# Windowed cross-attention: the output projection one step later in the order of TensorE

### Which function is being tuned?

```python
q = split(rmsnorm(x_tokens, gamma_q) @ Wq.T)
kn = rmsnorm(ctx, gamma_kv)
k, v = split(kn @ Wk.T), split(kn @ Wv.T)
mask = (jnp.abs(ctx_pos - ctx_index_per_token[:, :, None]) <= 1)[:, None]
scores = jnp.einsum('bhqd,bhkd->bhqk', q, k) / math.sqrt(hd)
w = jnp.where(mask, jnp.square(jax.nn.relu(scores)), 0.0)
denom = jnp.maximum(w.sum(-1, keepdims=True), EPS_DEN)
out = jnp.einsum('bhqk,bhkd->bhqd', w / denom, v)
return x_tokens + out.transpose(0, 2, 1, 3).reshape(B, T, D) @ Wo.T
```

### What was edited?

From step 5 on (`LATER`) TensorE takes the output of pair g - 3 behind the values of step g, ahead of the query; until then it is that of pair g - 2, behind the query. Step 4 takes none. ScalarE, GpSimd and VectorE take their work of these steps in another order.

```diff
+LATER = 5
 # POOL
-                for g in range(NP):
-                    if g + 2 < NP:
-                        columns_low(g + 2)
-                    if g == NP - 1:
-                        weigh_prior(0).then_inc(prior_wv, 1)
-                        weigh_prior(1).then_inc(pair_wv, 1)
-                    elif g >= 1:
+                for g in range(LATER):
+                    columns_low(g + 2)
+                    if g >= 1:
                         weigh(g - 1)
                     if g >= 3:
                         residual(g - 3)
+                for g in range(LATER, NP - 1):
+                    weigh(g - 1)
+                    residual(g - 3)
+                    if g + 2 < NP:
+                        columns_low(g + 2)
+                weigh_prior(0).then_inc(prior_wv, 1)
+                weigh_prior(1).then_inc(pair_wv, 1)
+                residual(NP - 4)
                 weigh_last()
                 residual(NP - 3)
 # ACT
+                for g in range(LATER, NP):
+                    values_copy(g, 0)
+                    if g + 2 < NP:
+                        columns_high(g + 2)
+                    attention_high(g - 2)
                     if g + 1 < NP:
                         values_copy(g, 1)
+                    square_tokens(g, 0)
+                    square_tokens(g, 1)
+                    if g == LATER + 1:
+                        context_high(len(GROUPS) - 1)
+                    copy_out(g - 3)
                     if g % 2 == 1 and g // 2 + 1 < B:
                         make_onehot(g // 2 + 1)
-                    if g % 2 == 0 and 2 <= g // 2 + 1 < B:
+                    if g % 2 == 0 and g // 2 + 1 < B:
                         spread_columns(g // 2 + 1)
                     if g + 1 < NP:
                         query_copy(g + 1)
-                    square_tokens(g, 1)
+                    rectify(g)
                     u = made_in(g)
                     if u is not None:
                         kv_high(u)
-                        if u + 1 < len(GROUPS):
-                            context_high(u + 1)
-                    rectify(g)
 # DVE
                 for g in range(3, NP - 1):
                     product(g, 0)
-                    weights(g - 1)
+                    u = made_in(g - 1)
+                    if g >= LATER and u is not None:
+                        rows_low(u)
+                    sums(g - 1)
+                    bound(g - 1)
+                    invert(g - 1)
+                    if g == LATER + 1:
+                        two_low(len(GROUPS) - 1)
+                    normalize(g - 1)
                     product(g, 1)
                     attention_low(g - 2)
                     reduce(g)
-                    u = made_in(g)
-                    if u is not None:
-                        context_step(u)
 # PE
                     keys(g, 1)
                     values(g, 1)
+                    if g >= LATER:
+                        project_out(g - 3)
                     if g % 2 == 1 and g // 2 + 1 < B:
                         spread(g // 2 + 1)
                     if g + 1 < NP:
                         query(g + 1)
                     u = made_in(g)
                     if u is not None:
                         kv_project(u)
-                    if g < NP - 1:
+                    if g < LATER - 1:
                         project_out(g - 2)
```

More of the change, by code:

```diff
@@ L896, in near @@
                 rectify(2)
-                for g in range(3, NP):
+                for g in range(3, LATER):
                     copy_out(g - 3)
@@ L904, in near @@
                     attention_high(g - 2)
+                    values_copy(g, 1)
+                    if g % 2 == 1:
+                        make_onehot(g // 2 + 1)
+                    else:
+                        spread_columns(g // 2 + 1)
+                    query_copy(g + 1)
+                    square_tokens(g, 1)
+                    rectify(g)
+                    u = made_in(g)
+                    if u is not None:
+                        kv_high(u)
+                for g in range(LATER, NP):
[3 more added lines that the diff above has]
+                    attention_high(g - 2)
                     if g + 1 < NP:
                         values_copy(g, 1)
+                    square_tokens(g, 0)
+                    square_tokens(g, 1)
+                    if g == LATER + 1:
+                        context_high(len(GROUPS) - 1)
+                    copy_out(g - 3)
                     if g % 2 == 1 and g // 2 + 1 < B:
                         make_onehot(g // 2 + 1)
-                    if g % 2 == 0 and 2 <= g // 2 + 1 < B:
+                    if g % 2 == 0 and g // 2 + 1 < B:
                         spread_columns(g // 2 + 1)
```

### What did one profiled run look like?

How to read it: one execution, slowest core, us unless ns; L and a number is a source line. 1 busy time by engine, 2 the same in 40 slices (tenths; PEclk the granted TensorE clock), 3 DMA queues, 4 the chain that set the end, 5 groups by cost and what they waited for, 6 DMA issues and landing times.

```text
span 124.2 us, 2776 instructions
## 1 busy us (share of the span) xinstructions
PE 117.3 (94%) x906; PEld 112.2 (90%) x906; DVE 101.4 (82%) x188; ACT 95.5 (77%) x236; POOL 87.8 (71%) x65
## 2 busy tenths in 40 slices
PE   6899999999999999999999999999999999997970
PEld 6699889969999999999999999999999999987860
DVE  3794599898989797979797969797978979899650
ACT  4364989879999979988889789888897989663400
POOL 5006693484829894989898949798989794949800
PEclk9999999999999999999999999999999999999998
DMA  3996332880565688669950665589760202020243
GB/s 62 244 359 204 87 75 71 199 326 24 165 220 173 163 215 317 172 173 210 365 189 18 183 232 163 172 259 278 237 233 32 84 0 84 0 90 0 84 168 104
DMA packets 11093, 19.98 MB, mean 161 GB/s; under 512 B 1584, under 2 KB 2864, under 8 KB 11072
## 3 DMA queue, kind: packets, MB, share of 16 engines
q1 hardware_dynamic: 10752, 19.31, 50.7%
q10 hardware_dynamic: 320, 0.43, 1.3%
HBM read 10.03 MB, written 4.19 MB: 114 GB/s over the span
## 4 chain that ended last, share of the span: by engine, by line
PE 84%; DVE 6%; DMA 3%; issue 2%; ACT 1%; SPq 0%; DVEq 0%; ACTq 0%
PE q_ps L1472 18%; PE o_ps L1472 16%; PE a_ps L1570 14%; PE k_ps L1540 9%; PE v_ps L1540 9%; PE kv_ps L1472 6%; DMA cT<-ctx_cols 3%; PE a_ps L1502 2%; PE kv_ps L1514 1%; PE o_ps L1490 1%; PE k_ps L1570 1%; PE v_ps L1461 1%; PE v_ps L1502 1%; DVE table L1089 1%; PE kv_ps L1502 1%
## 5 line engine op out<-in xcount | busy, mean ns | idle before, releaser
L599 POOL TENSOR_TENSOR wv<-v_sb,w_sb 128x1536 f32<-128x1536 f32 x14 | 39.5, 2823 | 2.4 <-DVE w_sb L1160 1.7
L589 POOL TENSOR_TENSOR xT_hl<-xT,xT_hl 128x512 fp32r<-128x512 f32 x16 | 20.8, 1301 | 24.6 <-ACT xT_hl L769 24.6
L1170 DVE TENSOR_TENSOR prod<-k_ps,q_sb 128x768 f32<-128x768 f32 x32 | 30.6, 956 | 7.9 <-PE k_ps L1540 7.2
L1178 DVE TENSOR_REDUCE score<-prod 128x96 f32<-128x1536 f32 x15 | 26.1, 1743 | 0.0
L1472 PE MATMUL q_ps<-wq_hl,xT_hl 128*128 128x256 f32 x192 | 26.1, 285 | 0.0
L802 ACT ACTIVATE v_sb<-v_ps 128x768 f32<-128x768 f32 x31 | 25.3, 816 | 0.4 <-PE v_ps L1540 0.3
L1472 PEld LDWEIGHTS q_ps<-wq_hl,xT_hl 128*128 128x128 f32 x192 | 24.5, 188 | 0.9 <-issue 0.2
L1472 PE MATMUL o_ps<-wo_hl,aT_hl 128*128 128x256 f32 x180 | 24.3, 284 | 0.0
L1472 PEld LDWEIGHTS o_ps<-wo_hl,aT_hl 128*128 128x128 f32 x180 | 22.6, 190 | 0.2
L1570 PE MATMUL a_ps<-ident,wv 128*128 128x128 f32 x168 | 20.6, 273 | 0.0
L1570 PEld LDWEIGHTS a_ps<-ident,wv 128*128 128x128 f32 x168 | 18.7, 141 | 0.0
(11 more groups left out here) (139 smaller groups left out, 151.3 us busy)
## 6 DMA issues: line engine op xcount, KB each, us to landing
xT<-x_cols SPq DMA_DIRECT2D x16, 256.0 KB, 4.1
x_sb<-x_rows SPq DMA_DIRECT2D x8, 512.0 KB, 5.2
out<-x_sb SPq DMA_DIRECT2D x15, 256.0 KB, 3.1
table<-kv_hi SPq DMA_DIRECT2D x12, 126.0 KB
table<-kv_lo SPq DMA_DIRECT2D x12, 126.0 KB
table<-kv_hi SPq DMA_DIRECT2D x9, 128.0 KB, 2.5
table<-kv_lo SPq DMA_DIRECT2D x9, 128.0 KB, 2.4
cT<-ctx_cols SPq DMA_DIRECT2D x1, 396.0 KB, 7.2
```

What stands on the lines that cost most here:

```text
L589: nc.gpsimd.tensor_tensor(xT_hl[:, g % 2, 1].rearrange("p s k t -> p (s k t)"), xT[:, g % 2].rearrange("p s k t -> p (s k t)"), xT_hl[:, g ...
L599: nc.gpsimd.tensor_tensor(wv[:, g % 2, :].rearrange("p (a d) -> p a d", d=HD), v_sb[:, g % 2, :].rearrange("p (a d) -> p a d", d=HD), w_sb ...
L1170: nc.vector.tensor_tensor(prod[:, s, :].rearrange("p (j d) -> p j d", j=WIN), k_win[:, 0:WIN * D].rearrange("p (j d) -> p j d", j=WIN), q_ ...
L1178: nc.vector.tensor_reduce(score[:, g % 2, :], prod[:, :, :].rearrange("p s n -> p (s n)").rearrange("p (a d) -> p a d", d=HD), AX.X, ALU.a ...
```

### How long did it take before?

| what | value |
|---|---|
| median of 3 runs (lowest to highest) | 127.04 us (125.64 to 128.19) |
| the profiled execution, its time | 125.98 us |
| the profiled execution, its span | 124.2 us |
| TensorE matmuls busy | 117.3 us (94%) |
| VectorE busy | 101.4 us (82%) |
| ScalarE busy | 95.5 us (77%) |
| GpSimd busy | 87.8 us (71%) |
| chain that ended last | TensorE 84%, VectorE 6%, DMA 3% |

### Did it help?

New time over old: 1.044, so slower.

The changed kernel takes 131.52 us (median of 5 runs), the kernel before 126.5 us (median of 5): ratio 1.044, interval 1.036 to 1.052. It is slower by about 5 us. The ratio compares fast runs alone, without a slow one of the kernel before (128.19 us), and so is a little above that of the medians. The profiled execution has a span of 129.6 us against 124.2.

The account below looks back on a forecast made before the run. TensorE was taken to set the loop's pace. A gain of 1.5 us from the moved output less 0.23 us in the tail, about 1.25 us off 127.04, gave 125.8 us, between 124.3 and 127.9.

Parts of the forecast that it names:

- The output moves into idle time at the end, worth about 1.5 us.: Last step: pair 12's output falls behind the last values, where TensorE has only filler and waiting; starts up to 1.5 us earlier.
- 1.25 was forecast: Whole kernel: 1.5 us gained by the moved output less 0.23 us lost in the tail, about 1.25 us off 127.04.
- The query's copy, now behind the query at the end of the step, delays the first product to 0.83 us into the step.: Later steps: first product starts at about 0.83 us instead of 0.60, ends at 1.8, barely before second keys at 1.93.
- The tail, forecast to lose 0.23 us: Tail: the last step's product, at 108.17 us before, opens it and was to come 0.23 us later.
- What the change adds is the query's copy alone, and VectorE's idle time covers it.: Loop: only the query's copy was counted as added, 0.23 us on the first product; VectorE keeps some idle time to catch up.
- The way to the other side: Eleven later steps: late query copy or column load on ScalarE delays products 0.2 us each; TensorE stalls 2.2 us; no separate chance.

### Why was the prediction wrong?

The main cause: the load of one pair's query columns came 3.2 us late. It stands behind twelve table copies in SyncE's queue, and the change made these start 2.6 us into step 9 instead of 0.5 us ahead of it. The larger part of the delay is GpSimd's new order: it makes the low part of the columns last in its step, and a load ahead of the copies waits for that. With GpSimd's old order alone the kernel took 128.07 us, and ScalarE's wait was 0.97 us. The smaller part, by the traces alone, is that TensorE now projects the keys and values for these tables behind the output of step 8. ScalarE stopped on the late load, TensorE then stood still for 3.27 us, and the next step ran at a mean granted clock of 0.77 of full speed and lost 1.5 us more. With that one load issued between the copies of the two batches, and nothing else changed, the kernel took 127.35 us instead of 131.52.

The second cause: a subtraction that VectorE takes in step 6 was put ahead of the normalization of the weights, where it waits 2.58 us for ScalarE. Moving it behind the step's reduction alone brought 130.14 us. With both mended the kernel took 125.19 us, against 126.02 for the kernel before, run beside it.

Point by point:

- *The output moves into idle time at the end, worth about 1.5 us.* Right. Step 4, which lost its output, is shorter by 1.33 us, the output of pair 12 runs in the last step, and the tail grows by 0.37 us only: 0.96 us net, where 1.25 was forecast. With the two waits mended the kernel is 0.9% faster than before (interval 0.4 to 1.4%), about 1.1 us; other steps moved too, so that this is not a clean measure of the one term.
- *The query's copy, now behind the query at the end of the step, delays the first product to 0.83 us into the step.* Right: it starts 0.81 us into step 10 and 0.83 us into step 15, and an undisturbed step keeps the length that it had before. The tail, forecast to lose 0.23 us, is longer by 0.37.
- *What the change adds is the query's copy alone, and VectorE's idle time covers it.* This step failed. The diff also reorders GpSimd, and the sum had no term for what waits for GpSimd in turn: SyncE's loads, and the table copies and the next load behind them. Nor had it one for the keys and values of step 8, which now come behind the output. Put at nothing, these delays made the wait of 3.2 us and, with the lower clock behind it, 4.2 us of the kernel's time. Nor did it price the subtraction ahead of the normalization against the place of its partner on ScalarE: 2.58 us of VectorE's time, and 1.4 us of the kernel's.
- *The way to the other side: a late column load or query copy stalls TensorE 0.2 us in each of eleven steps, 128.0 us.* The load was rightly named, but taken as a small delay that comes back in every step. It was one wait of 3.2 us, in the one step whose load stands behind the copies.

How little room there was could have been read from the trace before. There the load of pair 13 was issued at 80.86 us and ScalarE took its columns at 85.12: 4.3 us. This load landed after 3.5 us, such loads in the median after 4.1, so that about 0.8 us was left for any delay of SyncE. In the changed kernel ScalarE was free for the columns 1.2 us after their issue, and they took 4.4 us.

### What carries over to other kernels?

When a change moves work that releases a buffer, follow the release into the queue that issues the transfers: whatever stands behind it in program order is late too, and the time from issue to need of each load, beside its landing time, says whether there is slack. When an instruction moves on an in-order engine, compare its new place with the place of its partner on the other engine, not only with its own data. What is not named in the plan of a reorder can move too, as the projection here did when the output went ahead of it. And a reorder that saves little in every step can be lost in one: compare step lengths, not averages.

### What did the runs show of the hardware?

- Issuing took SyncE's time: the twelve copies from SBUF to SBUF held SyncE for 0.8 us each on average (9.8 us in all), while a load of columns took 0.3 to 0.6 us.
- A pause of 3.27 us of TensorE was followed by a step at a mean granted clock of 0.77 of full speed (7.30 us instead of 5.70). From 95.0 to 97.8 us, 1.4 us after TensorE had started again, the clock stood at 0.50, the lower of its two levels of 1.2 and 2.4 GHz. After a pause of 1.47 us, in step 6, it stayed at 1.00.
- A subtraction on VectorE with both operands in SBUF took 0.42 us alone and 1.48 us when GpSimd's addition of 1.29 us had started 0.09 us ahead. It ended 0.28 us behind that addition. By the Trainium skill ("SBUF — State Buffer", section "SBUF: two separate sides") such an instruction and one of GpSimd that reads SBUF contend for a shared pair of ports, and the one that starts first holds it for its whole length. These durations agree in the main, though the 0.28 us is less than the 0.42 that the subtraction takes alone.
